# Cross attention in chunks: scores, mask and attention on small tiles of the array, q, k and V without padded copies

### Which function is being tuned?

```python
qh, kh, vh = (ctx.transpose(0, 2, 1) @ W.T + b for each third of W_in)  # (N, 32 chunks, 64, 8 heads, 32)
scores = einsum('bnqhd,bnkhd->bnhqk', qh, kh) / sqrt(32)
scores = scores + where(mask[keys] > 0, 0.0, -1e9)
attn = softmax(scores)
out = einsum('bnhqk,bnkhd->bnqhd', attn, vh).reshape(N, T, C)
out = (out @ W_out.T + b_out).transpose(0, 2, 1) * mask + x
return (out - mean(out, axis=2)) * rsqrt(var(out, axis=2) + 1e-5)      # over the 2048 tokens
```

### What was edited?

- **Mask and scores** run on 32x64 tiles: the array is used as four tiles of 32 rows (one head's channels) and 64 columns (one chunk's queries), at (0, 0), (32, 64), (64, 0) and (96, 64). There are 4 mask matmuls of 256 columns and 48 score matmuls of 64 columns per step. The scores of heads 0 and 1 go into the first half of one bank, those of 2 and 3 into the first half of another, which together are the one `s_bank`.
- **Attention** keeps 48 matmuls on 64x32 tiles; head h takes chunk (h + turn) % 2, and each chunk writes its own bank of the one `o_bank`.
- **q, k and V** are written by ScalarE, VectorE and GpSimd straight to where the matmuls read them (`q_sb`, `k_sb`, four `v_sb`); `q_dense`, `k_dense`, `v_dense`, the zeros and 14 transfers a unit go. The V columns need no reordering of the weights at the start.
- **Three banks** (`ring`) go round between the projections of q/k (turn 2i) and V or y (turn 2i + 1); `ring_emptied` says what has to be done before a turn. `s_bank`, `t_bank` and `o_bank` are single, `s_bank` and `o_bank` of two banks each.
- **Order.** TensorE: scores of i, attention of i - 4, transposes of i - 3, q/k (j = i + 5), V or y. VectorE: low q, maximum of i, sum of i - 1, shift of i, reciprocal, low part of the transposed probabilities of i - 3, y, low V, statistics one step later. ScalarE: V, transposed probabilities, attention's result, q/k, Exp of i, context, output tiles (every second step). GpSimd: x added, low k, root, low result and context one step later, probabilities of i - 1 last. `z_sb` has two copies.
- **Start.** The first projection needs only k's weights and the context; the weights of V and the output are turned between the first projections, and the bias of y at step 0.

The core of the diff:

```diff
-NEG_PARTS = (-998244352.0, -1753088.0, -2560.0)
+NEG_ROWS = ((32, -51968.0), (2, -8585216.0), (1, -989855744.0))
...
-        qk_bank = bank("qk_bank")
-        vy_bank = bank("vy_bank")
-        s_bank = [bank(f"s_bank{i}") for i in range(2)]
-        t_bank = [bank(f"t_bank{i}") for i in range(2)]
-        o_bank = [bank(f"o_bank{i}") for i in range(2)]
+        ring = [bank(f"ring_bank{i}") for i in range(3)]
+        s_bank = bank("s_bank", 2)
+        t_bank = bank("t_bank")
+        o_bank = bank("o_bank", 2)
...
+        def ring_emptied(turn):
+            while turn >= 2 * -5:
+                i, late = turn // 2, turn % 2
+                if not late and i + 5 < UNITS * 4:
+                    v, j = (i + 5) // 4, (i + 5) % 4
+                    return (qk_hi_done, i + 6) if j < G else (q_lo_done, v * G + j - 1)
+                if late and i % 2 == 1 and -3 <= i <= 2 * UNITS * 2 - 5:
+                    return v_lo_done, (i + 3) // 2 + 1
+                if late and i % 2 == 0 and i >= 10:
+                    return y_masked, (i - 10) // 2 + 1
+                turn -= 3
+            return None
...
-                    wait(pe, at, shifted, SB, r - 1)
+                    wait(pe, at, shifted, SB, r)
...
+                    for quarter in range(4):
+                        rows, dst, place = scores(quarter)
+                        cols = masked[v % 2][rows, q * STEP:(q + 1) * STEP]
+                        nc.tensor.matmul(dst.rearrange("p g c k -> p g (c k)"), neg_w[rows, :],
+                                         cols.unsqueeze(1).to_broadcast([QUARTER, G, STEP]),
+                                         start=True, stop=False, skip_group_check=True, tile_position=place)
+                    for g in range(G):
+                        for c in range(2):
+                            chunk = slice((2 * q + c) * CHUNK, (2 * q + c + 1) * CHUNK)
+                            for k, (a, b) in enumerate(((HI, HI), (HI, LO), (LO, HI))):
+                                for quarter in range(4):
+                                    rows, dst, place = scores(quarter)
+                                    ins = nc.tensor.matmul(
+                                        dst[:, g, c, :], q_sb[v % 2][rows, g, a, chunk], k_sb[v % 2][rows, g, b, chunk],
+                                        start=False, stop=k == 2, skip_group_check=True, tile_position=place)
...
+                    wait(pe, at, pt_lo_done, SB, r + 1)
+                    if r % 2 == 0:
+                        wait(pe, at, v_lo_done, SB // 2, w + 1)
+                        wait(pe, at, o_hi_done, SB // 2, w)
...
                     wait(pe, at, normed, SB, r + 1)
-                    wait(pe, at, pt_lo_done, SB, r - 1)
+                    wait(pe, at, pt_lo_done, SB, r)
```

More of the change, by code:

```diff
@@ L66 @@
 LOOPS = N - 3
-LAST = STEPS + 16
+LAST = STEPS + 22
 class At:
@@ L327, in step @@
             def step(at):
[L328 to L341, removed]
+                waits = []
                 v_ctx, v_mask, v_x = ctx_load_of(at), mask_load_of(at), x_load_of(at)
@@ new lines, in step @@
+                if r is not None:
+                    wait(act, at, turned, SB, r + 1)
+                    wait(act, at, attended, SB, r - 1)
+                    nc.scalar.activation(pt_hi[r % 2][:, :], t_bank[:, :], ACT.Copy).then_inc(pt_hi_done, 1)
+                h = o_of(at)
+                if h is not None:
+                    v, half = h // 2, h % 2
+                    wait(act, at, attended, SB, 2 * h + 2)
+                    wait(act, at, y_proj, UB * G, (v - 1) * G)
+                    wait(act, at, o_lo_done, SB // 2, h - 1)
+                    whole = o_whole[h % 2][:, :, :].rearrange("p g (s c t) -> p (g s) c t", c=2, t=CHUNK)
+                    nc.scalar.activation(whole, o_halves(), ACT.Copy)
+                    nc.scalar.activation(
+                        o_hi[v % 2][:, :, 256 * half:256 * half + 256].rearrange("p g (s c t) -> p g s c t", c=2, t=CHUNK),
+                        o_halves(), ACT.Copy).then_inc(o_hi_done, 1)
@@ L519, in step @@
+                r = scores_of(at)
+                if r is not None:
+                    wait(act, at, shifted, SB, r + 1)
+                    nc.scalar.activation(probs[r % 4][:, :], probs[r % 4][:, :], ACT.Exp).then_inc(exp_done, 1)
+                v = ctx_split_of(at)
+                if v is not None and not first_unit(at, v):
+                    split_context(at)
                 bv = out_of(at)
@@ L561, in step @@
[L561 to L569 removed]
+                if at.i in (-4, -3):
+                    copy_weights(at.i + 6)
@@ new lines, in step @@
+                    ins.then_inc(scored, 1)
+                r = scores_of(at, 4)
+                if r is not None:
+                    q, w = r % SU, r // 2
+                    wait(pe, at, pt_lo_done, SB, r + 1)
+                    if r == 0:
+                        wait(pe, at, q_lo_done, UB * G, 1)
+                    if r % 2 == 0:
+                        wait(pe, at, v_lo_done, SB // 2, w + 1)
+                        wait(pe, at, o_hi_done, SB // 2, w)
+                    for g in range(G):
+                        for turn in range(2):
+                            for k, (part, pt) in enumerate(((HI, pt_hi), (LO, pt_hi), (HI, pt_lo))):
+                                for quarter in range(4):
+                                    c, side, up = (quarter + turn) % 2, quarter // 2, quarter % 2
+                                    rows = slice(64 * c, 64 * c + 64)
+                                    head = slice(QUARTER * quarter, QUARTER * (quarter + 1))
+                                    pcol = (side * G + g) * P + CHUNK * up
+                                    ins = nc.tensor.matmul(
+                                        o_tile(c, g, r % 2)[head, :],
+                                        v_sb[w % VS][rows, r % 2, part, P * g + head.start:P * g + head.stop],
+                                        pt[r % 2][rows, pcol:pcol + CHUNK],
+                                        start=k == 0, stop=k == 2, tile_position=(64 * c, head.start))
+                    ins.then_inc(attended, 1)
```

464 lines of the change are left out of this document (197 added, 267 removed).

### Where does the old version spend its time?

One profiled execution on the slowest core, in us unless ns is written; L12 is line 12 of the kernel. 1 busy time (PEld: TensorE's weight loads), 2 busy tenths in 40 slices (PEclk: granted clock), 3 DMA queues, 4 the chain that ended last, 5 costly groups with the idle time before them and its releaser, 6 DMA issues.

```text
span 1276.2 us, 49257 instructions
## 1 busy us (share of the span) xinstructions
PE 1235.8 (97%) x20504; PEld 1008.5 (79%) x20504; DVE 1026.7 (80%) x1901; ACT 870.9 (68%) x1488; POOL 925.9 (73%) x843
## 2 busy tenths in 40 slices
PE   5999999999999999999999999999999999999983
PEld 3888888888888888888888888888888888888862
DVE  5778878878888888878878888888878878888892
ACT  4666776867667676776867667676776867667662
POOL 4577777768777777777768777777777768777763
PEclk9999999999999999999999999999999999999997
DMA  4877687787868777787787878777687877878662
GB/s 121 187 154 160 152 199 174 194 173 168 209 148 216 162 178 189 160 211 162 183 179 179 203 150 213 163 185 189 150 213 162 200 171 161 211 153 212 128 164 84
DMA packets 504126, 222.38 MB, mean 174 GB/s; under 512 B 412768, under 2 KB 446560, under 8 KB 503904
## 3 DMA queue, kind: packets, MB, share of 16 engines
q1 hardware_dynamic: 503904, 219.23, 74.1%
HBM read 84.94 MB, written 33.55 MB: 93 GB/s over the span
## 4 chain that ended last, share of the span: by engine, by line
PE 94%; DVE 2%; ACT 1%; issue 1%; POOL 1%; DMA 0%; ACTq 0%; SPq 0%; DVEq 0%; POOLq 0%
PE qk_bank L705 28%; PE vy_bank L705 16%; PE vy_bank L772 14%; PE s_bank L730 13%; PE o_bank L796 9%; PE t_bank L741 9%; PE s_bank L721 6%; POOL z_sb L468 0%; DMA w_rows<-in_L_xattn_W_in_dram 0%; DVE probs L633 0%; DVE pt_lo L639 0%; ACT w_t L526 0%; ACT q_dense L559 0%; DVE q_dense L613 0%; DVE row_max L601 0%
## 5 line engine op out<-in xcount | busy, mean ns | idle before, releaser
L432 POOL TENSOR_TENSOR probs<-probs,row_inv 128x512 f32<-128x512 f32 x256 | 267.9, 1047 | 72.6 <-DVE row_inv L646 72.5
L543 ACT ACTIVATE probs<-probs 128x512 f32<-128x512 f32 x256 | 164.5, 643 | 148.1 <-DVE probs L633 147.9
L468 POOL TENSOR_TENSOR z_sb<-y_sb,x_sb 128x512 f32<-128x512 f32 x128 | 165.2, 1291 | 123.2 <-DVE y_sb L624 123.1
L458 POOL TENSOR_TENSOR ctx_lo<-ctx_raw,ctx_hi 128x512 fp32r<-128x512 f32 x128 | 162.4, 1291 | 92.9 <-ACT ctx_hi L484 92.9
L730 PEld LDWEIGHTS s_bank<-k_sb,q_sb 128*128 128x128 f16 x3072 | 193.1, 98 | 30.1
L730 PE MATMUL s_bank<-k_sb,q_sb 128*128 128x128 f16 x3072 | 213.1, 219 | 0.0
L624 DVE SCALAR_TENSOR_TENSOR y_sb<-vy_bank,y_bias,mask 128x512 f32<-128x512 f32 x128 | 96.1, 751 | 128.7 <-PE vy_bank L705 128.7
L639 DVE TENSOR_TENSOR pt_lo<-t_bank,pt_hi 128x512 f16<-128x512 f32 x256 | 175.1, 684 | 23.4 <-ACT pt_hi L569 23.2
L705 PE MATMUL qk_bank<-ctx_hi,w_hi 128*128 128x512 f32 x512 | 182.6, 437 | 7.1 <-ACT k_dense L555 4.1
L607 DVE TENSOR_REDUCE row_sum<-probs 128x8 f32<-128x512 f32 x256 | 173.0, 676 | 17.6 <-ACT probs L543 17.4
L450 POOL TENSOR_TENSOR o_lo<-o_whole,o_hi 128x512 fp32r<-128x512 f32 x128 | 164.9, 1288 | 21.2 <-ACT o_hi L537 21.1
(11 more groups left out here) (67 smaller groups left out, 2558.3 us busy)
## 6 DMA issues: line engine op xcount, KB each, us to landing
ctx_raw<-in_ctx_dram SPq DMA_DIRECT2D x64, 512.0 KB, 7.0
k_sb<-k_dense SPq DMA_DIRECT2D x256, 128.0 KB
q_sb<-q_dense SPq DMA_DIRECT2D x128, 256.0 KB, 4.8
v_sb<-v_dense SPq DMA_DIRECT2D x512, 64.0 KB, 5.1
x_sb<-in_x_dram SPq DMA_DIRECT2D x64, 512.0 KB, 7.5
mask<-in_mask_Bx1x_ff_dram SPq DMA_DIRECT2D x64, 256.0 KB, 4.1
out_dram<-w_rows SPq DMA_DIRECT2D x32, 512.0 KB, 4.2
out_dram<-w_t SPq DMA_DIRECT2D x32, 512.0 KB, 6.2
```

Of the source, the lines that this page charges most:

```text
L432: pool.tensor_tensor(p3, p3, inv, ALU.mult).then_inc(normed, 1)
L468: pool.tensor_tensor(z_sb[:, v % UB, g, :], y_sb[:, :], x_sb[v % 2][:, g, :], ALU.add) \
```

### How fast was the old version?

| | us |
|---|---|
| median of three runs | 1279.96 |
| the profiled execution | 1278.01 |
| its span | 1276.2 |
| PE busy | 1235.8 (97%) |
| DVE busy | 1026.7 (80%) |
| POOL busy | 925.9 (73%) |
| ACT busy | 870.9 (68%) |

### Did it help?

New time over old: 0.954, so faster.

The kernel after takes 1221.19 us (median of four runs, 1216.5 to 1226.05), the one before 1280.14 in the same comparison: ratio 0.954, 95% interval 0.9524 to 0.9557. The forecast was 1211, its range 1180 to 1262. The profiled run of after took 1216.5 us, the lowest of the four. Ratios leave out runs more than 1.5% above the fastest of their kernel, which concerns only two of the ten of four_pass.

A forecast was written before the change was run, and what follows sets the result against it. TensorE's stream was taken as the bound, busy 1235.8 of 1276.2 us. 1278.0 - 61 (steps) - 9 (start) + 1 (end) = 1209, with the median 2 above the profiled run: 1211 us; 8-in-10 range 1180 to 1262.

The forecast's parts named there:

- What bounds the kernel: Whole kernel: TensorE's stream is the time, busy 1235.8 of 1276.2 us, 94% of the chain; no other engine holds it up.
- The ledger: TensorE's price per step for everything the change touches: 1.555 us before, 1.31 after, so 0.24 us less a step.
- the transposes' first load: First fp32 weights of the transposes, now standing behind tiles: 0.07 us a step.
- The nearest row: Attention on four 64x32 tiles stands in for the untraced 32x64 tiles: 30 ns for four matmuls abreast.
- Weights of 64 columns: Mask and score tiles: the wider weight load takes 22 ns, hidden under the 30 ns stream; the skill's rule gives 53 ns.
- Rivals 1 and 2: Mask and scores: tiles sharing columns alternate, 1322 us, 8%; or the weight load sets the pace, 1287 us, 9%.
- Single buffers and the ring: Single score and transpose banks and rotating projection banks: slacks of 1.7 to 2 us a step, so costed at nothing.
- Rival 3: Steady steps: VectorE's late shift stops TensorE with one score bank, 0.5 us each fourth step, +32 us, 1243 us; 13%.
- The middle: 256 steady steps fall from 4.80 to 4.56 us each: -61 us.
- the stream of more small instructions: TensorE: an unseen cost making the kernel slower, given 2% and no size.
- The start: Before the first scores: first projection begins earlier, scores at 21 to 25 us instead of 34.09; -9 us (-4 to -13).
- The end: From the last scores on, 38.5 us through GpSimd, VectorE and ScalarE: +1 us (-2 to +3) for the single transpose bank.

The follow-up runs named there:

- four_pass: Changed kernel with a fourth scores product added (low part by low part), 64 score matmuls a step for 48; 1289.28 us, ratio 1.0053.
- pair_shared: Changed kernel with score matmuls reordered: all of quarters 0 and 2, which share 64 columns, then 1 and 3; 1270.19 us, ratio 0.9931.
- whole: Changed kernel with mask and scores back on the whole array, 2 and 12 matmuls, all else kept; 1263.89 us, ratio 0.9879.
- stats2: Changed kernel with each VectorE statistics instruction issued twice, once into a spare tile; 1224.98 us, ratio 0.9568.
- two_pass: Changed kernel without the third scores product (q's low part by k's high part), 32 score matmuls a step for 48; 1203.96 us, ratio 0.9408.
- pad_good: Changed kernel with idle TensorE waits filling each step to 256 instructions, a block meant to begin at the mask; 1406.07 us, ratio 1.0963.
- pad_bad: Changed kernel with idle TensorE waits filling each step to 256 instructions, a block meant to begin at the attention's end; 1356.73 us, ratio 1.0625.

### Why was the prediction right, and where not?

- *What bounds the kernel*: right; TensorE before and after, 94% of the chain.
- *The ledger*: 1.555 to 1.31 forecast, to about 1.24 measured in an undisturbed step (1.555 less the 0.31 between 4.80 and 4.49): the step fell by 0.276 to 0.31 us, not 0.24, inside the bounds. Entry 0.09 and mask together came to 0.23 in the chain (0.20 forecast). Scores and the change of shape were 0.48 (0.53 forecast), so the up to 0.08 us for waits between the shapes, of which I took half, isn't there. Attention and way back were 0.48 (0.51). For the transposes' first load I took 0.07; the chain's 0.59 for 0.45 also holds the way back from the tiles; from start to start they take 0.41, and 0.37 before, so the load is about 0.04. The nearest row, the attention on four 64x32 tiles, was the right one to lean on: 30 ns for four there, 32 here. (A column costs 0.43 to 0.45 ns by the rows that the prediction names for 0.42 to 0.45; the sum doesn't change by it.)
- *Weights of 64 columns*: right. Hidden: at 53 ns a load the scores would be 0.64 us and more. The rule of the Trainium skill cited in the prediction is refuted for these tiles by the 0.39 us. Rivals 1 and 2 fall with it, and with pair_shared.
- *Single buffers and the ring*: right at nothing (whole: step unchanged; stats2: +3.8 us for 52 us more of VectorE). TensorE waits for VectorE's shift four times, 2.7 us. Rival 3 falls. But the reason given, slack in an open chain, holds only with the third bank.
- *The middle*: forecast -61 us, measured -46. This is the step that failed. -70 came from the tiles, better than forecast, and the stops took 24 back, which the prediction had at 2% as "the stream of more small instructions" with no price. The page of before showed what was needed to ask: its instruction queue, and 20504 matmuls that were to become 30488. In sum -46 for -61; the end, missed to the other side, gave 6 of the 15 us back, so that the total came within 10 us of the forecast partly by luck.
- *The start*: -9 forecast, -10.2 measured, from these rows against the earlier trace rows:

```profile
8.04 4.82 PE ring_bank L676 x12
...
23.81 0.39 PE s_bank L712 x48
```

- *The end*: +1 forecast, -5.4 measured, a miss. The chains of before and of after at the end:

```profile
1242.90 2.87 PE vy_bank L705 x6
...
1250.72 2.44 PE vy_bank L705 x6
...
1264.40 0.69 DVE stats L660
```

```profile
1181.25 0.30 PE s_bank L703 x4
...
1202.77 0.69 DVE stats L625
```

From the last statistics on both take 11.8 us. All of the 5 us lies between the last scores and them (26.7 us, and 21.4 from 1181.38 on). Two of them are y's projections, 2.87 and 2.44 us in before for 1.60 in the middle, and that is the clock. TensorE was busy for 2.20 of the 4 us from 1238 on, and then the granted clock fell, later once more; in after, with 2.25 busy of the 4 us from 1182 on, it stays at 1.00 to the last matmul. Before, columns as in the earlier trace rows:

```profile
1242.00:1246.00 4.00, 3.86 (x58) 3.07 (x58) 1.54 (x5) 0.64 (x2) 2.27 (x2) 0.57 0.00 0
...
1250.00:1254.00 4.00, 3.15 (x54) 2.24 (x52) 0.81 (x2) 0.60 (x1) 0.26 (x1) 0.69 0.18 70
```

Of the other three I don't know the place. As whole has 3.9 of the 5.4 without tiles, most of it belongs to the new order and the banks, not to the tiles.
- "Wrong if the step is over 4.72 us or the middle gains under 40": 4.494 (4.540 as a mean) and 46.

### What carries over to other kernels?

Where the heads of an attention are narrow (32 channels here), give each a tile of its own size: four 32x64 tiles at work took 32 ns where two took 27, also where two share columns, but it pays only while all four are fed in turn. Keep tile stages of different shape next to each other (moving them apart cost 0.21 us a step). When a change multiplies short TensorE instructions, look at the instruction queue of the page, and at what loads run beside it (that they delay it is likely here, not shown), and count stops by their place modulo a block before blaming another engine. When banks are taken away, ask where in its reader's queue the read stands: at the end of a chain that begins with the same producer it closes a loop (+259 us), at the top it cost 39.

### What did the runs show of the hardware?

- In after, TensorE goes on 2.2 to 2.6 us after the packet of a 16 KB block of instructions starts, and a run of 200 short ones (1.0 us) can outrun it: stops of up to 1.33 us in after, 2.7 in two_pass.
- Waits that are long fulfilled are not free on TensorE: they begin 0.106 us apart. Some 15 more instructions a step made 185 us (pad_good), by idle time ahead of the mask (73.6 us), by stops (70) and by the clock behind them; placed elsewhere in the block, as many left 0.6 us of idle time ahead of the mask (pad_bad).
- Behind a stop of 2.7 us the granted clock stood at 0.50 for 3 us (two_pass), some 3 us behind one of 1.6, with 0.57 us more of idle time between, it was 0.70 over 4 us (pad_good); in after, with stops of up to 1.33 us, it was 1.00 wherever I read it.
- 32x64 tiles that share their 64 columns run abreast: 0.66 us for 24 pairs, against 0.65 for pairs that share none.
